# Layer-norm statistics of the first sequence moved into a loop of their own ahead of the weight rewriting

**Profile.** How to read it: one execution, slowest core, us unless ns; L and a number is a source line. 1 busy time by engine, 2 the same in 40 slices (tenths; PEclk the granted TensorE clock), 3 DMA queues, 4 the chain that set the end, 5 groups by cost and what they waited for, 6 DMA issues and landing times.

```text
span 5736.7 us, 61517 instructions; the slowest of 8 cores (5696.5 to 5736.7 us)
## 1 busy us (share of the span) xinstructions
PE 3508.6 (61%) x14338; PEld 1415.7 (25%) x14338; DVE 2445.0 (43%) x4379; ACT 1623.1 (28%) x3110; POOL 444.1 (8%) x822
## 2 busy tenths in 40 slices
PE   0022357777776445777777548585858585858585
PEld 0022222222221122222222113132313231323231
DVE  6555312212111522122121165666665666666665
ACT  0033224444444022444445302020202020202020
POOL 0011200000001100000000201010101010101010
PEclk9999977776766766777777578797979797979798
DMA  7766500000000420000000135666666666565656
GB/s 226 213 235 218 149 8 6 7 6 7 6 6 3 136 70 9 6 7 6 6 10 3 24 125 162 206 191 208 192 208 190 211 188 206 187 210 190 209 187 211
DMA packets 305693, 667.21 MB, mean 116 GB/s; under 512 B 46280, under 2 KB 62664, under 8 KB 304328
## 3 DMA queue, kind: packets, MB, share of 16 engines
q1 hardware_dynamic: 236840, 469.87, 26.3%
q0 software_dynamic: 54688, 143.07, 7.3%
q10 hardware_dynamic: 13824, 50.34, 2.9%
HBM read 536.87 MB, written 130.02 MB: 116 GB/s over the span
## 4 chain that ended last, share of the span: by engine, by line
PE 28%; DVE 25%; ACT 16%; issue 15%; DMA 13%; DVEq 1%; POOL 1%; ACTq 1%; SPq 1%; POOLq 0%
PE pS L180 16%; PE pU L180 8%; ACT big L655 6%; PE pT L180 4%; DVE wsB L958 3%; DVE ln2f L968 3%; DVE jF L945 3%; ACT ln2f L966 3%; ACT jF L949 3%; DVE jF L1092 2%; DMA wsB<-s_t 2%; DVE i16a L1095 2%; DMA l_all<-rrow 2%; DMA s_wd<-wsA 1%; DMA s_wu<-wsA 1%
## 5 line engine op out<-in xcount | busy, mean ns | idle before, releaser
L180 PE MATMUL pS<-big,wsA 128*128 128x512 bf16 x4096 | 950.3, 386 | 128.9 <-DVE ln2f L968 96.7
L180 PE MATMUL pU<-big 128*65 128x512 bf16 x1280 | 580.0, 505 | 364.1 <-ACT big L655 338.9
L180 PE MATMUL pS<-wsA,big 128*128 128x512 bf16 x2048 | 555.6, 421 | 381.8 <-DVE big L1100 289.2
L180 PEld LDWEIGHTS pS<-big,wsA 128*128 128x128 bf16 x4096 | 389.0, 99 | 688.3 <-issue 277.8
L180 PE MATMUL pS<-wqk,big 128*128 128x256 bf16 x2048 | 401.0, 378 | 135.5 <-DVE qkbuf L619 88.2
L655 ACT ACTIVATE big<-pT,mbias 128x512 bf16<-128x512 f32 x640 | 410.6, 685 | 224.7 <-PE pS L180 128.5
L584 DVE TENSOR_REDUCE statq<-big 128x8 f32<-128x512 bf16 x128 | 87.6, 684 | 886.7 <-ACT big L576 705.7
L185 ACT ACTIVATE mv<-mv 128x1 f32<-128x1 f32 x128 | 25.8, 202 | 1549.8 <-DVE mv L820 474.7
L180 PE MATMUL pS<-ident,big 128*128 128x128 bf16 x768 | 102.4, 289 | 526.5 <-DVE wsA L414 281.1
L655 ACT ACTIVATE big<-pS,mbias 128x512 bf16<-128x512 f32 x640 | 412.8, 692 | 22.0 <-PE pS L180 22.0
L180 PEld LDWEIGHTS pS<-wsA,big 128*128 128x128 bf16 x2048 | 195.4, 104 | 726.8 <-issue 581.2
(11 more groups left out here) (174 smaller groups left out, 3895.2 us busy)
## 6 DMA issues: line engine op xcount, KB each, us to landing
wsA<-s_wd SPq DMA_DIRECT2D x512, 256.0 KB, 4.8
wsA<-s_wg SPq DMA_DIRECT2D x256, 256.0 KB, 3.1
wsA<-s_wu SPq DMA_DIRECT2D x256, 256.0 KB, 3.8
s_t<-wsB POOLq DMA_DIRECT2D x256, 256.0 KB, 2.5
wsB<-s_t SPq DMA_DIRECT2D x256, 256.0 KB, 4.7
wsB<-s_x SPq DMA_DIRECT2D x64, 512.0 KB, 4.7
wsB<-x_in SPq DMA_DIRECT2D x48, 512.0 KB, 4.2
wsB<-wg ACTq DMA_DIRECT2D x32, 512.0 KB, 5.9
```

Of the source, the lines that this page charges most:

```text
L180: e.matmul(o, l, r, start=a, stop=b, tile_position=t_, skip_group_check=True),
```

**Timings so far.**

| what | value |
| --- | --- |
| median of 2 runs | 5735.57 us |
| the profiled execution | 5738.25 us |
| span of its slowest core (core 4) | 5736.7 us |
| spans of the 8 cores | 5696.5 to 5736.7 us |
| 0 to 255 us | weight sums, loads on the ScalarE queue |
| 255 to 292 us | three scales, one after the other, then the first x load |
| 292 to 678 us | layer norm of sequence 0 with the 96 weight tiles |
| in 294.4 to 641.0 us: VectorE, ScalarE, TensorE busy | 185.7, 125.2, 104.0 us |
| in 294.4 to 641.0 us: DMA share, rate | 0.66, 219 GB/s |

**Task.**

```python
# attention
y = layernorm(x)
qk = y @ W_qk / sqrt(D) ; q, k = layernorm per head
A = softmax(causal(q k^T / 64)) ; out = (A @ v) @ W_out / 32
x = x + layernorm(out)
# feed-forward with ternary weights and 8-bit activations
scale = 1 / clip(mean(abs(w)), 1e-5)
wq = clip(round(w * scale), -1, 1) / scale
x = x + layernorm(down(silu(gate(x)) * up(x)))
```

**Change tried.** For sequence 0 the statistics leave the loop. A new loop ahead of it loads all 16 tiles of x, issued from the ScalarE queue, takes their mean and variance on VectorE and has ScalarE turn each variance into 1/sqrt; the results go to statq (two columns per tile). The old loop loads x a second time and goes straight to the normalisation, which waits for that load, for the last ScalarE operation of the new loop, and for the copy-out of two steps earlier. Sequence 1 is as it was.

```diff
+        if s == 0:
+            g_st1 = {}
+            for tt in range(NT):
+                xstg = bigf(PW0 + (tt % 4) * 2048, 1024)
+                if tt >= 4:
+                    w = [("pv", g_st1[tt - 4])]
+                else:
+                    w = [("pv", g_wqk_pwf)]
+                tok = DMA("s", lambda e, xstg=xstg, src=xs[tt * 128:(tt + 1) * 128, :]:
+                          e.dma_start(xstg, src), w, queue="s")
+                OP("v", lambda e, xstg=xstg: e.bn_stats(bn6[:, 0:6], xstg[:, 0:512]),
+                   [tok], "pv")
+                OP("v", lambda e, xstg=xstg: e.bn_stats(bn6[:, 6:12], xstg[:, 512:1024]),
+                   [("pv", P.n("pv"))], "pv")
+                OP("v", lambda e, tt=tt: e.bn_aggr(statq[:, 2 * tt:2 * tt + 2],
+                                                   bn6[:, 0:12]), [("pv", P.n("pv"))], "pv")
+                OP("v", lambda e, tt=tt: e.tensor_scalar(
+                    statq[:, 2 * tt + 1:2 * tt + 2], statq[:, 2 * tt + 1:2 * tt + 2],
+                    1.0, EPS_LN, ALU.mult, ALU.add), [("pv", P.n("pv"))], "pv")
+                rsq(statq[:, 2 * tt + 1:2 * tt + 2], statq[:, 2 * tt + 1:2 * tt + 2],
+                    [("pv", P.n("pv"))])
+                g_st1[tt] = P.n("pv")
+            g_st1s = P.n("ps")
         for tt in range(NT):
             if s == 0:
                 xstg = bigf(PW0 + (tt % 4) * 2048, 1024)
...
+                w = [("pv", g_a1[tt - 4])] if tt >= 4 else [("pv", g_st1[NT - 4 + tt])]
...
             sl = tt % 2
...
+            if s == 0:
+                OP("v", lambda e, sl=sl, xstg=xstg, tt=tt: e.tensor_scalar(
+                    lnt(sl), xstg, statq[:, 2 * tt:2 * tt + 1],
+                    statq[:, 2 * tt + 1:2 * tt + 2], ALU.subtract, ALU.mult),
+                   [tok, ("ps", g_ev.get(tt - 2, g_st1s))], "pv")
```

More of the change, by code:

```diff
@@ L451, in build @@
         g_a1 = {}
+        g_ev = {}
+        if s == 0:
[21 more added lines that the diff above has]
+            g_st1s = P.n("ps")
         for tt in range(NT):
@@ L463, in build @@
                       e.dma_start(xstg, src), w)
[L464 to L472, removed]
-            sl = tt % 2
[L474 to L477, removed]
+            sl = tt % 2
+            if s == 0:
[3 more added lines that the diff above has]
+                   [tok, ("ps", g_ev.get(tt - 2, g_st1s))], "pv")
+            else:
+                OP("v", lambda e, xstg=xstg: e.bn_stats(bn6[:, 0:6], xstg[:, 0:512]),
+                   [tok], "pv")
+                OP("v", lambda e, xstg=xstg: e.bn_stats(bn6[:, 6:12], xstg[:, 512:1024]),
+                   [("pv", P.n("pv"))], "pv")
+                OP("v", lambda e: e.bn_aggr(mv2[:, 0:2], bn6[:, 0:12]),
+                   [("pv", P.n("pv"))], "pv")
+                OP("v", lambda e: e.tensor_scalar(mv2[:, 2:3], mv2[:, 1:2], 1.0, EPS_LN,
+                                                  ALU.mult, ALU.add), [("pv", P.n("pv"))], "pv")
+                rsq(mv2[:, 3:4], mv2[:, 2:3], [("pv", P.n("pv"))])
+                sv = P.n("ps")
+                OP("v", lambda e, sl=sl, xstg=xstg: e.tensor_scalar(lnt(sl), xstg,
+                                                                    mv2[:, 0:1], mv2[:, 3:4],
+                                                                    ALU.subtract, ALU.mult),
+                   [("ps", sv)], "pv")
             vln = P.n("pv")
@@ L493, in build @@
                 OP("s", fev, [("pt", tv), ("ps", P.n("ps"))], "ps")
+            g_ev[tt] = P.n("ps")
             g_a1[tt] = P.n("pv")
```

**Estimate beforehand.** Between 292 and 678 us the prediction took the loop through two staging slots (copy out, store landing, refill) to set the pace, no engine being full. +97 us for the new loop, -57 us back: +40 us, 5776 us, range 5735 to 5815 us.

**After the run.** The edit cost 0.62% of the run time.

| | before | changed |
| --- | --- | --- |
| median, us | 5743.18 (19 runs) | 5780.53 (20 runs) |
| lowest to highest, us | 5726.36 to 5787.28 | 5770.77 to 5815.3 |
| ratio to before, 95% interval | | 1.0062 (1.0043 to 1.0080) |
| profiled execution: slowest core's span, us | 5736.7 | 5787.0 |
| profiled execution: mean span of the 8 cores, us | 5717.7 | 5764.0 |

The change costs time, 0.43 to 0.80%. At 5743 us the ratio is 36 us (25 to 46).

The account below looks back on a forecast made before the run.

Parts of the forecast that it names:

- The cost of the loop: New loop ahead of sequence 0's steps: sixteen serial tiles at 6.5 us, 104 us, less the old first load: +97 us.
- The gain in the steps: Sequence 0's steps: half of VectorE's 105.7 us wait, some 53 us, plus a few us of statistics: -57 us.
- The reason given: In the steps, VectorE's 105.7 us wait for 1/sqrt is largely ScalarE's 139.4 us wait for stores through two staging slots.
- the split of this term: Of 57 us back in the steps, some 53 us from VectorE's wait and a few us from statistics.
- The sum: Whole kernel: +97 us for the loop, -57 us in the steps, +40 us, 5776 us.
- What follows the steps: Stages behind 678 us: nothing should change, as all later stages stay as they are.
- The other side: Strongest way to faster: 148 us back against 97 us, 5685 us; needs stores that never hold ScalarE.

**Why the prediction was right.**

The kernel became slower by 0.62% (0.43 to 0.80%), 5780.53 us against 5743.18 us. The main cause is one property of the new loop: each load of x is issued by ScalarE, behind the ln and exp that need the statistics of the tile before, so 16 tiles of load and statistics run one after the other. From the first load of x to the first normalisation the changed kernel took 103.1 us, against 7.3 us before (means of the eight cores), and the 16 steps behind it, with the weight tiles, gave back only 46.3 us (337.6 against 383.9 us). With the same loads issued by SyncE, and nothing else altered, the stretch ahead of the steps took 37.4 us instead of 103.1 us and the kernel was faster than before, ratio 0.9954 (0.9938 to 0.9971).

**The cost of the loop.** The prediction said that the four buffers bring no overlap, that a tile costs a lone load of 3.75 us and 2.76 us of statistics, 6.5 us in all, 104 us for sixteen, of which about 7 us had stood ahead of the steps before: +97 us. Measured on the mean of the cores: +95.8 us, 6.4 us a tile. With the loop added and the steps left with their own statistics, the same stretch took 105.0 us. Each part of that sum had been a duration in the trace before: of a load of x that went out with no other load ahead of it (four weight loads were issued right behind it), and of the same operations. The Trainium skill, "PSUM — Partial Sum Buffer", section "Engine vs sequencer instructions", says that the queues of ScalarE, VectorE and GpSimd are strictly first in, first out. By that rule a load that stands behind ln and exp is not issued before these two have gone out, and the timeline agrees: the second load was issued at 284.51 us, 0.13 us after the start of the exp (284.38 us), with its buffer free all along.

**Who issues it.** The Trainium skill, "DMA: Bandwidth & Descriptors", section "Issuing engines are not separate DMA queues", says that issuing from several engines saves only the time to issue, since all transfers run on the same 16 DMA engines. The runs do not contradict it: loads from SyncE landed no sooner, in the median 4.5 to 6.0 us by core against 3.5 us from ScalarE. But what the issuing engine had in front of a load was worth 65.7 us here, against 0.33 us for one issue, 16 times.

**The gain in the steps.** The prediction said that of the 105.7 us that VectorE waited at the normalisation for ScalarE's 1/sqrt half comes back, 53 us, and a few us of statistics, 57 us in all. Measured: 46.3 us. With the new loop added and the old statistics kept in the steps, these took 385.1 us, within 1.2 us of before, so moving the statistics out is what gave the 46.3 us. The reason given holds: the wait was mostly ScalarE's own wait for stores through two staging slots. Four slots instead of two in the kernel before, with no statistics moved, cut it from 114.0 to 27.1 us (core 4, all 16 steps). In the changed kernel the wait for the 1/sqrt was 0.7 us, but VectorE waited 115.5 us for transposes, against 15.7 us before, while ScalarE's waits for stores went only from 157.2 to 148.4 us. What was mis-sized is the split of this term. On core 4, where the steps became 48.2 us shorter, VectorE's busy time fell by 28.9 us and its idle time by only 19.3 us. So the wait gave back about a fifth and not half, and the statistics, put at a few us, gave nearly all of their work, 26 us. The two errors have opposite signs, and that their sum came within 11 us of the measured gain is luck.

**The sum.** Forecast: +97 - 57 = +40 us, 5776 us. The traces, one execution each: +95.8 - 46.3 = +49.5 us. The timed runs: +36 us by the ratio (25 to 46). What follows the steps did not change (5048 and 5045 us), as forecast.

**The other side.** The prediction's way to a faster kernel was that all of the wait and all of the statistics come back, 148 us; that needed stores that never hold ScalarE. With four staging slots instead of two in the changed kernel ScalarE's waits for stores fell to 16.2 us and the steps by another 56 us, and even then the ratio to before was 0.9979 (0.9957 to 1.0001): the serial loop, 103.5 us there, takes up the whole gain. The fastest kernel of all was the one before with four slots and no statistics moved, ratio 0.9835 (0.9812 to 0.9858).

**What to carry to other kernels.**

Before a load is put on the queue of an engine that computes, look at what stands between it and the load before it on that engine: if an operation there needs the first load's data, the number of buffers does nothing, and a tile costs latency plus work; a queue that holds nothing dependent gave the overlap here (37.4 against 103.1 us). Issuing several loads ahead of the first dependent operation should give it as well, as far as buffers reach; that was not run. When one engine waits long for a tiny operation of another, ask what that other engine was waiting for: here two more staging slots were worth 95 us in the kernel before, and moving the tiny operation and its statistics out of the way was worth 46 us in the steps, which a loop of 103 us ahead of them more than used up. And an engine's idle time is no measure of a gain: once its wait is removed it runs ahead to the next full buffer and waits there.

**What the runs showed of the hardware.**

The same 512 KB load of x landed 3.5 us after its issue in the median when one at a time was under way. With up to four under way the medians of the eight cores were 4.5 to 6.0 us; on core 4, the one with 6.0 us, the rate rose from 108 to 245 GB/s, and on the others it was 258 to 271 GB/s: later landings and more throughput together. The 256 KB weight stores landed, in the median on core 4, in 3.1 to 4.1 us at 214 GB/s in the steps of the kernel before, in 4.1 to 4.8 us at 244 GB/s in those of the changed kernel, and in 7.3 to 8.0 us at 288 GB/s and a DMA share of 0.91 in those of the changed kernel with four slots; that is the highest rate that the steps of core 4 reached in any of the six kernels. That the DMA engines bind there is read from the share and the waits; it was not tested by itself.
